# Regrouping the tokens of a second expert FFN in a fused Macaron block: 2, 4, 5 and 5 chunks for 4, 4, 4 and 4

## The chip, the cores and the metric

The kernel runs on one core of a Trainium2 chip. The metric is the device time of one execution in microseconds (us).

## The reference

8192 tokens of 128 channels (32 sequences of 256) pass through three residual steps, all in float32:

```python
x = x + 0.5 * ffn(layernorm(x))
x = x + attention(layernorm(x))
x = x + 0.5 * ffn(layernorm(x))
```

`ffn` sends each token to one of 8 experts, the one with the largest gate logit (`argmax(x @ gate_w.T + gate_b)`). An expert is two layers, 128 to 512 with ReLU and 512 to 128. `attention` has 16 heads of 8 channels. Head h looks only at tokens whose position is h modulo 4, inside a segment of 256 tokens, so that each head has 64 queries and 64 keys in a segment; softmax and the weighted sum follow. The three steps share one set of FFN weights, and no layernorm has a learned scale.

## The kernel before, in words

**Layout.** A chunk is 512 tokens: 128 partitions times R = 4 tokens. There are 16 chunks, each with 4 tiles of 128 tokens, one for each residue modulo 4. `x_sb` holds all tokens on chip.

**An FFN as sorted tiles.** The kernel computes only the chosen expert of each token. For this it sorts: from the logits VectorE finds each token's expert (`pick`, a generator of seven operations), TensorE counts with triangular and all-ones matmuls how many earlier tokens chose the same expert (`rank`), and VectorE turns this into the row of a sorted buffer in HBM (`place_rows`, in `region_row` of the expert). GpSimd scatters each tile of 128 tokens to those rows with one indirect DMA (line 461). Each expert's region is then read back in tiles of 128 rows by SP (`load_rows`, line 389) into a ring of 40 tiles. 64 tiles of tokens need at most 71 sorted tiles (`WORK`), as regions are padded to whole tiles.

**The tile loop** (`experts`). For each of the 71 tiles VectorE normalises the tokens (line 814, `x_stage`, up to four tiles ahead), TensorE transposes them (line 1083) and VectorE copies the result (line 830); TensorE multiplies by the first weights (line 1093), which ScalarE has copied for this tile (line 516); ScalarE applies ReLU (line 498); TensorE multiplies by the second weights two tiles later (line 1104); VectorE adds bias and residual (lines 836 and 844). GpSimd stores the rows to their tokens with an indirect DMA (line 469).

**Groups and lists.** Not all tokens need to be sorted before the first tile starts. `groups` splits an FFN's 16 chunks into four groups; a group is picked, ranked, placed and scattered as a whole. From the counts of a group `list_tiles` makes a list of tiles that are full by then: of n scattered tiles of tokens at least n - 7 tiles are full, and the number is cut to a multiple of 4 (`spans`). In the second FFN the lists made after groups 1, 2 and 3 reach to tiles 24, 40 and 71. SP loads the tiles of a list only when all scatters of its group have landed (`wait_landed`), and for the last list when the padding rows have been stored. `logits` and the like are sized by the largest group, 6 chunks.

**The attention loop.** `attention_step(j)` for j = -3 to 17 is a software pipeline over chunks: in step j TensorE makes q, k, v of chunk j+2, transposes chunk j+3, makes the scores of j+1 (line 1165), transposes the probabilities of j (line 1176), multiplies them with v (line 1209). VectorE divides the result of chunk j-1 by the sum (lines 886 and 888, `attended`), takes layernorm statistics of chunk j-2 (line 633), and subtracts the maxima of chunk j+1 (lines 911 and 913). GpSimd adds the attended rows of a chunk to `x_sb` (line 446, `add_attended`), and VectorE's statistics of that chunk wait for this addition (`x2_ready`).

**Routing of the second FFN inside the attention loop.** Let `seen` be the number of chunks up to the end of a group. The logits are taken and the variance computed in step seen+1, the reciprocal and three operations of `pick` follow in step seen+2, the rest of `pick` in seen+3, `rank` (TensorE) and `place_rows` (VectorE) in seen+4. ScalarE takes the square root (`deviation`, line 485) in step at+chunks+1, with a table load before it and another before the next exponential. The list of group 1 is made in three portions in the steps seen+4 to seen+6. The list of group 2, and everything of group 3 after its variance and logits, is spread over the tiles of the FFN; TensorE ranks group 3 at tile 12.

**The order on each queue** is written out by hand. For GpSimd it is `pool_order`: per FFN the scatters of groups 0, 1 and 2, then `ahead` = 14 stores (second FFN), the scatters of group 3, the other stores. Up to `UNDER_WAY` = 3 of these DMAs may be in flight; each issue waits for the landing of the third before it. `attended_ahead` says before which item of that order which chunks' attended rows are added. With t counted from the first scatter of group (1,0), it is chunks 0 to 7 at t = 0, chunk 8 at 4, then one chunk every fourth item, chunk 15 at 32, which is the first scatter of group (1,2). `tiles_ahead_of` holds an item back until ScalarE has finished a number of tiles, two tiles for each three items. SP's order is: loads of list 1, of list 2, the padding rows, loads of list 3.

Of the kernel before, what the change touches and what calls it, by code (L numbers as in the profile page):

```python
# [52 lines left out]
def macaron_kernel(nc, x, w_qkv, b_qkv, gate_w, gate_b, w1, b1, w2, b2, consts, out):  # L53
# [4 lines left out]
    CHUNKS = TOKENS // (P * R)  # L58
# [1 line left out]


    groups = {(0, 0): (0, 2), (0, 1): (2, 4), (0, 2): (6, 6), (0, 3): (12, 4),
              (1, 0): (0, 4), (1, 1): (4, 4), (1, 2): (8, 4), (1, 3): (12, 4)}
    phases = list(groups)
    phase_no = {k: i for i, k in enumerate(phases)}
    LAST = 3
# [76 lines left out]
    pool_no = {item: q for q, item in enumerate(pool_order)}  # L143

    def tiles_ahead_of(q):
        f = int(q >= len(pool_order) // 2)
        k = q - pool_no["rows", (f, 2), 0]
        return f, max(2 * k // 3 - (7, 4)[f], 0)  # L150

    seen = sum(groups[1, 0]) + 4
    row = pool_no["rows", (1, 0), 0]
    attended_ahead = {row: range(seen), **{row + 4 * (c - seen + 1): (c,) for c in range(seen, CHUNKS)}}


    RANK_TILE = (1, 12)  # L160
# [23 lines left out]
    with ExitStack() as ctx:  # L184
        def sb(name, shape, dt=F32):
            return ctx.enter_context(nc.sbuf_tensor(name, shape, dt))
# [68 lines left out]
        rows = {k: sb(f"rows_{k[0]}{k[1]}", [P, groups[k][1] * R], U32) for k in phases}  # L255
# [164 lines left out]
        def _(pool):  # L420
# [28 lines left out]
            for q, item in enumerate(pool_order):  # L449
                for c in attended_ahead.get(q, ()):  # L450
                    add_attended(c)
                f, tiles = tiles_ahead_of(q)
                if tiles:
                    pool.wait_ge(relu_done, f * WORK + tiles)
                if item[0] == "rows":
                    _, k, t = item
                    if t == 0:
                        pool.wait_ge(routed, phase_no[k] + 1)
                    if q >= UNDER_WAY:
                        pool.wait_ge(landed[q % UNDER_WAY], 16 * (q // UNDER_WAY))  # L460
                    pool.indirect_dma_start(  # L461
                        out=sorted_rows, out_offset=bass.IndirectOffsetOnAxis(ap=rows[k][:, t:t + 1], axis=0),
                        in_=x_sb[:, groups[k][0] * R + t, :], in_offset=None).then_inc(landed[q % UNDER_WAY], 16)
                else:
                    _, f, i = item
                    s = ring(f, i)
                    pool.wait_ge(y_ready if f == 0 else y_summed, number(f, i) + 1)
                    pool.wait_ge(landed[q % UNDER_WAY], 16 * (q // UNDER_WAY))
                    pool.indirect_dma_start(  # L469
                        out=(x1, out)[f], out_offset=bass.IndirectOffsetOnAxis(ap=tile_no[:, s, :], axis=0),  # L470
                        in_=y_rows[:, s, 0:(OUT_W, D)[f]], in_offset=None, bounds_check=TOKENS - 1,
                        oob_is_err=False).then_inc(landed[q % UNDER_WAY], 16)
# [808 lines left out]
```

## Time and profile before

| | us |
|---|---|
| median of 3 runs | 498.88 (498.12 to 501.45) |
| the profiled execution | 497.29 |
| its span, first to last instruction | 495.5 |
| TensorE busy | 425.6 (86%) |
| ScalarE busy | 349.1 (70%) |
| VectorE busy | 316.7 (64%) |
| GpSimd busy | 275.4 (56%) |

The span is that of one execution; 1.8 us of its time lie outside it. Busy times are sums over the whole span, and the four stages (routing of the first FFN, first FFN, attention, second FFN) differ in what holds them. In the profile PE is TensorE, DVE VectorE, ACT ScalarE, POOL GpSimd, SP the engine that issues most loads. L461 is line 461 of the kernel. "Idle before <- X" names who ended a wait. The granted clock is a share of TensorE's full 2.4 GHz; 0.50 is the lower level, 1.2 GHz.

### The profile page before, as it was taken

To read this page: it belongs to the slowest core of one execution; us is meant where nothing else is said; L and a number is where in the kernel's file an instruction comes from. 1 tells how busy PE (TensorE), PEld (TensorE's weight loads), DVE (VectorE), ACT (ScalarE), POOL (GpSimd) and SP (SyncE) were. 2 spreads that over 40 slices of the span, in tenths; PEclk is the share of its full clock that TensorE was granted. 3 is DMA by queue.
4 is the path that set the end of the run, shared out by engine and by line. 5 is a ranking of instruction groups with operands and counts; after the bars stand their busy time and mean duration, and the time that the engine had idled before them with its cause. 6 is when DMAs were issued, how large, how long until landed. Compare 5 with 4: busy or idle time off the path is not lost.

```text
span 495.5 us, 13248 instructions
## 1 busy us (share of the span) xinstructions
PE 425.6 (86%) x3914; PEld 403.2 (81%) x3914; DVE 316.7 (64%) x1214; ACT 349.1 (70%) x988; POOL 275.4 (56%) x304
## 2 busy tenths in 40 slices
PE   2899549999999999928789878876799999999994
PEld 1899539899999999925677666755799999999994
DVE  0646767666666666514788899897486855555551
ACT  0422128858888888607999979763598888888881
POOL 2037777767777767520000038376677777677654
PEclk9999999989999999955899898865699999999998
DMA  8981142253433211158000001011524135321100
GB/s 229 333 233 56 58 131 70 87 159 104 118 98 92 72 39 47 37 136 223 1 1 2 2 20 53 24 52 48 160 87 129 54 95 151 101 72 42 40 30 17
DMA packets 53124, 43.38 MB, mean 88 GB/s; under 512 B 9629, under 2 KB 47778, under 8 KB 52928
## 3 DMA queue, kind: packets, MB, share of 16 engines
q1 hardware_dynamic: 43696, 24.41, 18.6%
q0 software_dynamic: 8640, 17.52, 10.6%
q8 instruction: 35, 0.57, 0.5%
q10 hardware_dynamic: 720, 0.60, 0.4%
q14 instruction: 33, 0.27, 0.2%
HBM read 23.82 MB, written 19.62 MB: 88 GB/s over the span
## 4 chain that ended last, share of the span: by engine, by line
PE 63%; DMA 10%; DVE 9%; POOL 6%; issue 5%; ACT 4%; SPq 1%; ACTq 0%; POOLq 0%; DVEq 0%
PE classes L1104 23%; PE bank L1093 16%; PE classes L1093 8%; DMA sorted_rows<-x_sb,rows 7%; POOL sorted_rows L461 6%; PE bank L1083 3%; PE bank L1141 3%; PE bank L1039 2%; DVE probs L913 2%; DVE row_max L911 2%; PE classes L1049 2%; PE classes L1165 2%; PE bank L1209 1%; DMA bqkv_sb<-in_b_qkv 1%; PE bank L1176 1%
## 5 line engine op out<-in xcount | busy, mean ns | idle before, releaser
L461 POOL DMA_INDIRECT sorted_rows<-x_sb,rows x128 | 124.5, 972 | 82.6 <-DVE rows L738 39.1
L1104 PE MATMUL classes<-w_sb,hT 128*128 x1136 | 150.3, 276 | 0.5 <-DVE y_rows L844 0.5
L1104 PEld LDWEIGHTS classes<-w_sb,hT 128*128 128x128 f32 x1136 | 138.5, 193 | 0.7 <-issue 0.7
L498 ACT ACTIVATE hT<-bank,stage_w 128x128 f32<-128x128 f32 x380 | 108.4, 369 | 36.1 <-PE bank L1093 35.6
L1093 PE MATMUL bank<-xT,stage_w 128*128 128x128 f32 x760 | 104.3, 282 | 0.3 <-DVE xT L830 0.3
L1093 PEld LDWEIGHTS bank<-xT,stage_w 128*128 128x128 f32 x760 | 96.3, 199 | 0.6 <-issue 0.6
L516 ACT ACTIVATE stage_w<-w_pack 128x516 f32 x142 | 91.5, 648 | 0.4 <-issue 0.4
L830 DVE COPY xT<-bank 128x128 f32<-128x128 f32 x142 | 41.1, 291 | 75.2 <-PE bank L1083 74.3
L469 POOL DMA_INDIRECT out_x<-y_rows,tile_rows x71 | 70.5, 994 | 32.5 <-issue 10.3
L469 POOL DMA_INDIRECT x<-y_rows,tile_rows x71 | 70.5, 994 | 29.9 <-DMA x<-y_rows,tile_rows 10.5
L498 ACT ACTIVATE hT<-classes,stage_w 128x128 f32<-128x128 f32 x188 | 53.7, 369 | 21.0 <-PE classes L1093 20.8
L814 DVE TENSOR_SCALAR x_stage<-tile_rows 128x128 f32<-128x128 f32 x142 | 51.2, 364 | 7.4 <-DMA tile_rows<-sorted_rows 7.3
L1083 PE MATMUL bank<-cst,x_stage 128*128 128x128 f32 x142 | 39.5, 281 | 18.3 <-DVE x_stage L814 17.1
L844 DVE SCALAR_TENSOR_TENSOR y_rows<-classes,residual 128x128 f32<-128x128 f32 x142 | 41.4, 291 | 19.9 <-PE classes L1104 7.3
L1093 PE MATMUL classes<-xT,stage_w 128*128 128x128 f32 x376 | 50.7, 279 | 0.2 <-issue 0.2
L1093 PEld LDWEIGHTS classes<-xT,stage_w 128*128 128x128 f32 x376 | 46.6, 195 | 0.6 <-issue 0.6
L446 POOL TENSOR_TENSOR x_sb<-x_sb,attended 128x128 f32<-128x128 f32 x16 | 7.3, 455 | 70.2 <-DVE attended L888 70.0
L490 ACT ACTIVATE xc_T<-bank 128x512 f32<-128x512 f32 x32 | 19.6, 617 | 37.0 <-PE bank L1039 37.0
L836 DVE SCALAR_TENSOR_TENSOR residual<-w_pack,tile_rows 128x128 f32<-128x128 f32 x142 | 40.7, 287 | 3.5 <-issue 1.4
L1039 PE MATMUL bank<-cst,x_sb 128*128 128x128 f32 x128 | 30.3, 385 | 8.9 <-DMA x_sb<-x 8.9
L1083 PEld LDWEIGHTS bank<-cst,x_stage 128*128 128x128 f32 x142 | 20.9, 147 | 18.6 <-issue 17.3
L1039 PEld LDWEIGHTS bank<-cst,x_sb 128*128 128x128 f32 x128 | 23.7, 218 | 10.8 <-issue 9.8
(115 smaller groups left out, 545.1 us busy)
## 6 DMA issues: line engine op xcount, KB each, us to landing
tile_rows<-sorted_rows SPq DMA_DIRECT2D x142, 68.0 KB
x_sb<-x SPq DMA_DIRECT2D x16, 268.0 KB, 5.2
x_sb<-in_x SPq DMA_DIRECT2D x16, 256.0 KB, 5.5
w_pack<-in_w SPq DMA_DIRECT2D x1, 2048.0 KB, 9.6
w_sb<-in_w SPq DMA_DIRECT2D x1, 2048.0 KB, 12.0
sorted_rows<-x_sb,rows POOLq DMA_INDIRECT x128
sorted_rows<-filler SPq DMA_DIRECT2D x17, 68.0 KB, 3.6
x<-y_rows,tile_rows POOLq DMA_INDIRECT x71
```

Of the source, the lines that this page charges most:

```text
L461: pool.indirect_dma_start(out=sorted_rows, out_offset=bass.IndirectOffsetOnAxis(ap=rows[k][:, t:t + 1], axis=0), in_=x_sb[:, groups[k][0] ...
L469: pool.indirect_dma_start(out=(x1, out)[f], out_offset=bass.IndirectOffsetOnAxis(ap=tile_no[:, s, :], axis=0), in_=y_rows[:, s, 0:(OUT_W, ...
L498: last = nc.scalar.activation(hT[:, n % HIDDEN, c, :], bank[n % HIDDEN][:, c * P:(c + 1) * P], ACT.Relu, bias=stage_w[:, n % WEIGHT_SLOTS, ...
L516: nc.scalar.activation(stage_w[:, n % WEIGHT_SLOTS, :], w_pack[:, bass.ds(expert[i], 1), 0:STAGED], ACT.Copy).then_inc(w_staged, 1)
L814: nc.vector.tensor_scalar(x_stage[:, n % DEEP, :], tile_rows[:, s, 0:D], tile_rows[:, s, C_MEAN:C_MEAN + 1], tile_rows[:, s, C_RSTD:C_RSTD ...
L830: nc.vector.tensor_copy(xT[:, n % DEEP, :], bank[6 + n % 2][:, 0:P]).then_inc(xT_copied, 1)
L836: nc.vector.scalar_tensor_tensor(out=residual[:, n % 3, :], in0=w_pack[:, bass.ds(expert[i], 1), STAGED:PACK], scalar=0.5, in1=tile_rows[: ...
L844: nc.vector.scalar_tensor_tensor(out=y_rows[:, s, 0:D], in0=bank[4 + n % 2][:, 0:D], scalar=0.5, in1=residual[:, n % 3, :], op0=ALU.mult, ...
L1039: last = nc.tensor.transpose(bank[stream_bank(n)][:, r * P:(r + 1) * P], x_sb[:, c * R + r, 0:D], ident)
L1083: nc.tensor.transpose(bank[6 + n % 2][:, 0:P], x_stage[:, n % DEEP, :], ident).then_inc(xT_done, 1)
L1093: last = nc.tensor.matmul(bank[n % HIDDEN][:, c * P:(c + 1) * P], stage_w[:, w, c * P:(c + 1) * P], xT[:, n % DEEP, :], start=True, stop=True)
L1104: last = nc.tensor.matmul(bank[4 + n % 2][:, 0:D], hT[:, n % HIDDEN, c, :], w2_sb[:, bass.ds(expert[i], 1), c, :], start=(c == 0), stop=(c ...
```

## The change

The second FFN's groups are (0, 2), (2, 4), (6, 5), (11, 5) and not four groups of 4 chunks (first chunk, number of chunks). So the steps of the attention loop in which each group is routed change (`seen` is 2, 6 and 11 and not 4, 8 and 12), the scatters of groups 0 to 3 are 8, 16, 20 and 20 and not 16 each, and the lists reach to tiles 16, 36 and 71. The table of additions is written out anew, and the second FFN's items of GpSimd's queue are counted from its first store, not from its first scatter of group 2, when they are held back. The first FFN stays as it is.

```diff
-              (1, 0): (0, 4), (1, 1): (4, 4), (1, 2): (8, 4), (1, 3): (12, 4)}
+              (1, 0): (0, 2), (1, 1): (2, 4), (1, 2): (6, 5), (1, 3): (11, 5)}
...
     def tiles_ahead_of(q):
         f = int(q >= len(pool_order) // 2)
-        k = q - pool_no["rows", (f, 2), 0]
+        k = q - pool_no[("rows", (0, 2), 0) if f == 0 else ("out", 1, 0)]
         return f, max(2 * k // 3 - (7, 4)[f], 0)
...
-    seen = sum(groups[1, 0]) + 4
-    row = pool_no["rows", (1, 0), 0]
-    attended_ahead = {row: range(seen), **{row + 4 * (c - seen + 1): (c,) for c in range(seen, CHUNKS)}}
+    attended_ahead = {pool_no["rows", (1, 0), 0] + t: chunks for t, chunks in {
+        0: range(6), 4: (6,), 8: (7, 8, 9), 12: (10,), 16: (11,), 20: (12,), 24: (13, 14), 28: (15,)}.items()}
```

With the new groups item 8 is the first scatter of (1,1), item 24 the first of (1,2) and item 28 its fifth.

## Rows read from the trace of the kernel before

**Rows 1.** Windows of whole stretches: length, busy us of each engine (instructions), granted TensorE clock, DMA share, GB/s.

```profile
253.81:286.30 32.49, 28.71 (x381) 22.94 (x380) 28.16 (x90) 31.36 (x86) 2.26 (x5) 0.95 0.01 3
...
286.30:337.55 51.25, 39.70 (x515) 31.82 (x513) 46.19 (x153) 38.92 (x97) 30.36 (x35) 0.81 0.12 40
...
356.00:495.00 139.00, 132.29 (x1197) 132.09 (x1195) 81.77 (x316) 113.41 (x345) 93.25 (x95) 0.99 0.26 76
```

**Rows 2.** Chain of waits, end of the attention: start us, us, what.

```profile
342.35 2.27 DMA sorted_rows<-x_sb,rows
...
346.87 1.90 DMA tile_rows<-sorted_rows
```

**Rows 3.** Timeline of VectorE: start us, us, line, operation, tiles, shapes, count, idle before.

```profile
337.55 0.29 DVE L888 TENSOR_TENSOR attended<-bank,inv_sum 128x128 f32<-128x128 f32 x1
...
340.12 0.29 DVE L938 COPY att_T<-bank 128x128 f32<-128x128 f32 x1 [1.50 <-PE bank L1187]
...
344.71 0.17 DVE L738 CAST rows<-rows_f 128x16 uint32<-128x16 f32 x1
...
344.80 0.86 DVE L633 BATCH_NORM_STATS2 stats_sb<-x_sb 128x6 f32<-128x128 f32 x4
...
346.41 0.28 DVE L678 TENSOR_TENSOR raw<-classes,raw_x 128x128 f32<-128x128 f32 x1
...
348.80 1.20 DVE L814 TENSOR_SCALAR x_stage<-tile_rows 128x128 f32<-128x128 f32 x4 [2.10 <-DMA tile_rows<-sorted_rows]
...
390.28 0.42 DVE L772 TENSOR_TENSOR chosen<-reached 128x256 f32<-128x256 f32 x1
```

**Rows 4.** Timeline of VectorE, the additions of v in two steps.

```profile
290.58 0.91 DVE L932 TENSOR_TENSOR v_pairs<-qkv,bqkv_sb 64x64 f32<-64x64 f32 x4
...
297.18 1.34 DVE L932 TENSOR_TENSOR v_pairs<-qkv,bqkv_sb 64x64 f32<-64x64 f32 x4
```

**Rows 5.** Timeline of TensorE: chunk 15's transposes, a rank, two transposes in the FFN.

```profile
337.90 1.97 PE L1176 MATMUL bank<-cst,probs 128*128 128x128 f32 x8 [2.50 <-DVE attended L888]
...
342.49 1.03 PE L1069 MATMUL classes<-onehot,ones 128*128 128x120 bf16 x15
...
415.41 0.27 PE L1083 MATMUL bank<-cst,x_stage 128*128 128x128 f32 x1
...
417.31 0.27 PE L1083 MATMUL bank<-cst,x_stage 128*128 128x128 f32 x1
```

**Rows 6.** Timeline of GpSimd: scatters, an addition and stores of the second FFN.

```profile
320.92 0.98 POOL L461 DMA_INDIRECT sorted_rows<-x_sb,rows  x1 [6.41 <-DVE rows L738]
...
325.72 0.46 POOL L446 TENSOR_TENSOR x_sb<-x_sb,attended 128x128 f32<-128x128 f32 x1
...
345.17 0.98 POOL L461 DMA_INDIRECT sorted_rows<-x_sb,rows  x1 [1.37 <-DVE rows L738]
...
365.61 0.96 POOL L461 DMA_INDIRECT sorted_rows<-x_sb,rows  x1 [0.30 <-DMA sorted_rows<-x_sb,rows]
...
385.56 0.96 POOL L461 DMA_INDIRECT sorted_rows<-x_sb,rows  x1 [0.30 <-issue]
...
405.96 0.96 POOL L461 DMA_INDIRECT sorted_rows<-x_sb,rows  x1 [0.30 <-issue]
```

**Rows 7.** Timeline and window of the first FFN at tile 16.

```profile
91.90 1.08 POOL L461 DMA_INDIRECT sorted_rows<-x_sb,rows  x1 [0.31 <-DMA sorted_rows<-x_sb,rows]
...
95.70 0.27 PE L1083 MATMUL bank<-cst,x_stage 128*128 128x128 f32 x1
...
98.53 0.35 DVE L814 TENSOR_SCALAR x_stage<-tile_rows 128x128 f32<-128x128 f32 x1 [4.12 <-DMA tile_rows<-sorted_rows]
...
98.94 0.33 PE L1083 MATMUL bank<-cst,x_stage 128*128 128x128 f32 x1 [1.17 <-ACT hT L498]
...
103.43 1.06 PE L1104 MATMUL classes<-w_sb,hT 128*128 x8
...
99.80:103.40 3.60, 3.60 (x17) 3.60 (x18) 2.24 (x11) 0.00 (x0) 2.79 (x3) 0.53 0.62 166
```

## The prediction

> **What bounds the kernel now.** I read the split of the span into stretches first [rows 1]. From 356 us to the end TensorE is busy 132.3 of 139.0 us, with GpSimd's last stores behind it: the second FFN is a row of 71 tiles at one every 1.90 us (two transposes in [rows 5]), and what starts it later or interrupts it is paid in full. The attention before it is a loop over 16 chunks. I call the start of chunk j-1's division (the attended rows) T(j). From T(3) = 253.81 to T(8) = 286.30 ScalarE is busy 31.4 of 32.5 us; from T(8) to T(15) = 337.55 it is VectorE, 46.2 of 51.3 us, with the routing of the second FFN among its work; then comes a tail of 11.25 us to the first staged tile at 348.80, in which no engine is near full. The chain of waits says what that tail hangs on [rows 2]: the fourth of the last four row scatters of group (1,1), issued at 342.35 once the attended rows of chunk 14 were added, its landing, SP's load of the tile, then the staging. VectorE was done with its own duties at 346.69 [rows 3], so the loads cost 2.1 us.
>
> **The attention, T(3) to T(15).** Group (1,0) shrinks to 2 chunks, so its statistics, picking and placing run in steps 3 to 6 and not 5 to 8; (1,1) keeps 4 chunks and moves two steps ahead; (1,2) has 5 and moves one ahead. A routing operation over 128 elements takes 0.29 us, over 256 it takes 0.42 [rows 3], so 1.1 ns an element: eleven operations on 64 elements fewer save 0.7 us for (1,0), 32 more cost 0.3 for (1,2), and the list of tiles of (1,1) with 16 slots for 24 saves 0.5 in its eight big operations. Before T(8) the moved work makes VectorE's 28.2 us (busy before T(8)) some 30.0, still under ScalarE's 31.4, so I add 0.2 us of friction. After T(8) VectorE loses the placing of (1,0) and the statistics of (1,1) (1.2 each) and 0.5 of the list, and gains the second half of the picking of (1,2) (1.5, from step 15 into step 14): 46.2 becomes 44.8. With its 5.1 us of idle time unchanged, T(15) comes 1.4 - 0.2 = 1.2 us earlier, at 336.35. The bounds are -4 (idle time halves as well) and +1 us.
>
> ScalarE's square root for group (1,0) and its table loads move from step 5 to step 3; their number stays, before T(8) as after it, so ScalarE's 31.4 and 38.9 us stay.
>
> GpSimd's scatters and additions now run from step 7 on and not from step 9. Where they first ran beside VectorE's four additions of v, those took 1.34 us, against 0.91 in the step before [rows 4]; in four later steps with scatters there are 0.0 to 0.1 us of this. So I take nothing for two steps more. The Trainium skill (GPSIMD Engine Reference, Specifications) has GpSimd's SBUF interfaces shared with VectorE, in contention when a VectorE instruction has two SBUF inputs, as these additions have. If each of the two steps paid the full 0.43 us, the sum would rise by 0.9 us, which speaks against the earlier scatters.
>
> **The tail, from T(15).** Three things change.
> (a) The 21 rank matmuls of (1,2) now stand in step 15, ahead of the transposes of chunk 15. Fifteen of the 16-tile form took 1.03 us at the lower clock [rows 5], the whole about 1.2; 20 tiles have half as many columns again, 1.8. They can start when the picking ends, 0.3 us before T(15), and end at T(15)+1.5; chunk 15's transposes start at T(15)+0.35 now [rows 5], so 1.1 us later. The copy of the transposed attended rows, T(15)+2.57 today [rows 3], becomes T(15)+3.7; the placing ends 1.05 later and GpSimd starts rows (1,2) at T(15)+5.0.
> (b) On GpSimd's queue the addition of chunk 15 stands behind the first four of those rows. In the same pattern the addition came 4.80 us after the first row and took 0.46 [rows 6]. So chunk 15 is added at T(15)+10.3. VectorE waits there for its statistics, and behind that wait are the variance, the logits of the last group and the staging of tiles 0 to 3, for which TensorE waits. From those statistics to the end of the logits it took 1.89 us (344.80 to 346.69): staging at T(15)+12.2, against 11.25 now.
> (c) The scatters of (1,1) end with the addition of chunk 12 and four more rows, before T(15), and SP needs only 16 tiles for them; the 2.1 us of waiting on loads go, but (b) takes their place. The placing of (1,2) also leaves step 16, where it was hidden or is now behind (b).
> Staging starts at 336.35 + 12.2 = 348.55: -0.25 us. The bounds: -2 if the lower clock lifts in step 15, +1.5 if the rank matmuls press fully.
>
> **The second FFN.** The rank of the last group has 20 tiles and not 16: 1.8 us for 1.2 at the lower clock, so about 0.3 more at the full one, less a little for the shorter gaps: 0.2. Routing work on VectorE grows by some 0.03 us an operation, under its own idle time (81.8 us busy of 139). The release of stores is looser by some 11 tiles, but stores and rows run back to back today, so they are held by GpSimd, not by that release: nothing.
> What does change is the deadline of the last list. It starts at tile 36 and not 40, and its 20 rows must all have landed first. I follow GpSimd's queue [rows 6]:
> - first row of (1,2) at 336.35 + 5.0 = 341.35; chunk 15's addition between; fifth row at 341.35 + 4.80 + 0.63 = 346.8.
> - 15 more rows. They cost 1.265 us each at best (4.80 us for the four, less the little before the addition, is nearly that) and 1.363 in the block from 345.17 to 365.61, which ran against loads of 24 tiles. Those loads are over by then, so 1.265: the last at 365.8.
> - 14 stores: from the last row of (1,2) to the first of (1,3) it is 385.56 - 365.61 = 19.95 now: 385.7. Their tiles and the routing are ready at 383.
> - 19 more rows at the present pace of this block, (405.96 - 385.56)/15 = 1.36: the last at 411.5.
> - from the last scatter's issue to the staging: 348.80 - 342.35 = 6.45 us in the second FFN, 98.53 - 91.90 = 6.63 in the first [rows 7]. I take 6.5; TensorE's transpose follows 0.41 later: 418.4.
> TensorE wants the transpose of tile 36 at 417.31 today [rows 5], with 0.2 more for the rank and 0.25 less for the start 417.25. It comes 1.15 us late; now tile 40 is wanted four tiles (7.6 us) later and its rows are there 12 us ahead.
> The price of being late stands in the first FFN, at tile 16 [rows 7]. The transpose came at 98.94, 1.34 us behind the rhythm (95.70 + 1.90); the output matmuls of the next tile waited for VectorE, which had stood at the staging with the earlier outputs behind it; and the clock fell, to 0.53 of full speed for 3.6 us. By 103.43 TensorE was 3.8 us behind (95.70 + 2 x 1.90 + 0.11 is where those matmuls belong), so 2.5 on top of the lateness. Here: 1.15 + 2.5 = 3.65 us. If the clock stays up, 1.9 of the 3.65 (half of 3.6 us at the lower level) are not paid; that is a rival below.
> Tile 16, the start of the second list, is safe: its last row at 365.8 gives a transpose by 372.7, and it is wanted at 417.31 - 20 x 1.90 = 379.3. At the end GpSimd's stores are some 5.6 us further behind at tile 14; today they catch up ten tiles before the end and would do so just in time, helped by the stall: nothing.
>
> **Sum.** -0.25 + 0.2 + 3.65 = +3.6 us against the profiled execution's own 497.29: 500.9. The median of the three runs is 1.6 us above that execution, which would make it 502.5; I take the middle, 501.7. About 1% (5 us) is what a measurement of this kernel can tell from no change; the forecast is within it.
>
> **Rivals.**
> 1. No stall. If the last block runs at 1.265 us a row, its last row starts at 409.7 and the transpose is ready at 416.6, before 417.25: -0.05 us, about 498. For it: the pace of other rows; against it: both FFNs show landing waits in such a block.
> 2. A short wait with the clock kept: 3.6 - 1.9 = +1.7 us, about 500. Against it is the first FFN's stall, the one case in this trace.
> 3. Slower. GpSimd's queue from the fifth row of (1,2) to the last of (1,3) is 49 intervals; 0.03 us more each makes tile 36 2.6 us late and the sum +5.1. The block 345.17 to 365.61 has just that pace. With that and one more landing wait: +6.5, about 504.5. It decides from a last row issued later than 413 us.
> 4. Faster. The 3.7 us of TensorE's clock at its lower level in the tail and the first tiles come back because the steps are more even, T(15) gains 3 instead of 1.2, and there is no stall: -6, about 492.5. For it: the stretch from 286 us on has a mean clock of 0.81 with idle gaps left by heavy steps; against it: TensorE has the same hole before the first tile.
> That the change does nothing is excluded: it alters which rows each list needs.
>
> **Chances.** Forecast 0.35, no stall 0.25, short wait 0.12, slower 0.20, faster 0.08. Slower by over 1%: 0.20 x 0.9 and 0.15 of the forecast, 0.23; faster by over 1%: 0.08; within: 0.69. The range leaves out most of case 4 and the far end of case 3: 496.0 to 507.0.
>
> **What would show it.** T(15) near 336.3; the addition of chunk 15 at T(15)+9.8 with VectorE idle ahead of its last statistics; no wait of the first staging on loads; last row of (1,3) at 411.5; a wait of the staging of tile 36 on its load and TensorE at half clock for some 3.6 us behind it. Wrong if tile 36 is staged on time, if the lists of (1,2) stall tile 16, or if T(15) moves by more than 4 us.

## The result, and the profile after

Over ten runs of each kernel the changed one takes 505.94 us (median) and the one before 498.50: a ratio of 1.014 (1.010 to 1.018), or some 7 us. Two later measurements of the same changed kernel, beside new runs of the one before, gave 1.008 (1.005 to 1.011) and 1.006 (1.003 to 1.010), so 3 to 4 us; by their medians it is 4.5 and 4.7 us. (Executions over 1.5% above a kernel's fastest are left out of the ratios, so a ratio can lie below that of the medians.) The profiled execution takes 498.61 us with a span of 496.8, only 1.3 us over before's 495.5.

Where these 1.3 us come from is read from the same windows as [rows 1], cut at the changed kernel's T(3), T(8), T(15), its first staging, and the stretch behind tile 36's transpose. Columns: length, busy us of TensorE, its weight loads, VectorE, ScalarE and GpSimd, granted clock, DMA share, GB/s.

```profile
254.15:286.97 32.82, 26.60 (x388) 21.43 (x396) 29.88 (x101) 30.44 (x81) 7.40 (x11) 1.00 0.04 11
286.97:334.22 47.25, 37.48 (x500) 30.12 (x488) 44.34 (x147) 39.12 (x99) 21.47 (x26) 0.86 0.12 38
334.22:346.72 12.50, 5.92 (x67) 5.18 (x65) 5.87 (x28) 3.28 (x6) 6.53 (x8) 0.64 0.32 92
417.20:420.60 3.40, 3.34 (x18) 3.32 (x18) 1.74 (x8) 0.00 (x0) 2.79 (x3) 0.56 0.61 174
```

ScalarE is still the busiest engine of the first window (30.44 of 32.82 us) and VectorE of the second. VectorE's work between T(8) and T(15) fell from 46.19 to 44.34 us and the stretch from 51.25 to 47.25. The last window shows part of the loss: 3.4 us with TensorE's clock near its lower level in the middle of the tile loop. The 1.3 us add up from four stretches: T(1) comes 1.2 us earlier (241.73 for 242.97), T(1) to T(15) is 2.1 us shorter, the tail to the first staging 1.25 longer, and the stretch from TensorE's first to its last transpose 3.4 longer.

VectorE's timeline, to set beside [rows 3] and [rows 4] (start us, us, line, operation; in brackets the idle time before it and who ended that):

```profile
284.23 1.35 DVE L932 TENSOR_TENSOR v_pairs<-qkv,bqkv_sb 64x64 f32<-64x64 f32 x4
...
310.69 1.22 DVE L932 TENSOR_TENSOR v_pairs<-qkv,bqkv_sb 64x64 f32<-64x64 f32 x4
...
334.22 0.29 DVE L888 TENSOR_TENSOR attended<-bank,inv_sum 128x128 f32<-128x128 f32 x1
...
344.53 0.87 DVE L633 BATCH_NORM_STATS2 stats_sb<-x_sb 128x6 f32<-128x128 f32 x4 [3.83 <-POOL x_sb L446]
...
346.72 1.11 DVE L814 TENSOR_SCALAR x_stage<-tile_rows 128x128 f32<-128x128 f32 x4 [0.22 <-DVE raw L678]
...
416.13 0.57 DVE L814 TENSOR_SCALAR x_stage<-tile_rows 128x128 f32<-128x128 f32 x1 [4.72 <-DMA tile_rows<-sorted_rows]
```

GpSimd's, to set beside [rows 6]: the first row of (1,2), the addition of chunk 15, the last row of (1,2), the first and last of (1,3).

```profile
339.23 0.98 POOL L461 DMA_INDIRECT sorted_rows<-x_sb,rows  x1 [4.19 <-DVE rows L738]
...
344.04 0.46 POOL L446 TENSOR_TENSOR x_sb<-x_sb,attended 128x128 f32<-128x128 f32 x1
...
363.66 0.96 POOL L461 DMA_INDIRECT sorted_rows<-x_sb,rows  x1 [0.31 <-DMA sorted_rows<-x_sb,rows]
...
384.27 0.97 POOL L461 DMA_INDIRECT sorted_rows<-x_sb,rows  x1 [0.30 <-issue]
...
409.22 0.96 POOL L461 DMA_INDIRECT sorted_rows<-x_sb,rows  x1 [0.30 <-DMA sorted_rows<-x_sb,rows]
```

TensorE's, around tile 36, and the last transpose of the stage:

```profile
412.70 0.27 PE L1083 MATMUL bank<-cst,x_stage 128*128 128x128 f32 x1
...
416.75 0.47 PE L1083 MATMUL bank<-cst,x_stage 128*128 128x128 f32 x1 [2.00 <-DVE x_stage L814]
...
417.28 2.07 PE L1104 MATMUL classes<-w_sb,hT 128*128 x8
...
420.66 1.06 PE L1104 MATMUL classes<-w_sb,hT 128*128 x8
...
483.11 0.27 PE L1083 MATMUL bank<-cst,x_stage 128*128 128x128 f32 x1
```

The last statistics of the attention wait 3.83 us for GpSimd's addition of chunk 15, which has four scatters ahead of it. The first staging no longer waits for a load. At tile 36 the chain is last scatter, landing, load, staging, transpose: a transpose every 1.90 us up to 412.70, then one 2.15 us late, then output matmuls at half speed (2.07 for 1.06 us). The output matmuls that follow the transpose at 412.70 start at 412.81; those that start at 420.66 are two tiles on and belong at 412.81 + 2 x 1.90 = 416.61. So TensorE is 4.05 us behind.

### The profile page after: what moved, and what is told of

It is laid out like the page before. It is cut to its first block, busy times and chain, and to the rows that moved or that the text cites. A ratio compares the mean times of both kernels' runs of the same rounds, so it can differ in the third digit from the quotient of the medians.

```text
span 496.8 us, 13244 instructions
## 1 busy us (share of the span) xinstructions
PE 422.8 (85%) x3914; PEld 400.8 (81%) x3914; DVE 315.9 (64%) x1214; ACT 349.7 (70%) x988; POOL 275.1 (55%) x304
## 4 chain that ended last, share of the span: by engine, by line
PE 55%; DMA 13%; DVE 9%; ACT 7%; POOL 7%; issue 6%; SPq 1%; ACTq 0%; POOLq 0%; DVEq 0%
PE classes L1104 21%; PE bank L1093 14%; DMA sorted_rows<-x_sb,rows 10%; PE classes L1093 7%; POOL sorted_rows L461 6%; PE bank L1083 3%; DVE probs L913 2%; PE bank L1141 2%; PE bank L1039 2%; DVE row_max L911 2%; PE classes L1049 2%; ACT k_by_head L558 1%; DMA bqkv_sb<-in_b_qkv 1%; PE bank L1176 1%; ACT probs L565 1%
## 5 line engine op out<-in xcount | busy, mean ns | idle before, releaser
L1039 PE MATMUL bank<-cst,x_sb 128*128 128x128 f32 x128 | 29.3, 375 | 9.8 <-DMA x_sb<-x 9.0
```

What stands on the lines that cost most here:

```text
L1039: last = nc.tensor.transpose(bank[stream_bank(n)][:, r * P:(r + 1) * P], x_sb[:, c * R + r, 0:D], ident)
```

## The experiments

One table carries most of the comparisons. It cuts each profiled span at four marks: T(1) and T(15) (VectorE's `attended` at line 888), the first staging, and TensorE's first and last transpose of the tile loop (line 1083). "Last scatter" is the issue of the last row of (1,3). All in us. A row e3 is the run with that number in its name; e1 and e9 are the changed kernel, e5 computes with the groups of before.

| | T(1) to T(15) | to the staging | first to last transpose | last transpose to end | last scatter | ratio to before (95%) |
|---|---|---|---|---|---|---|
| before | 94.58 | 11.25 | 132.36 | 13.7 | 405.96 | |
| changed | 92.49 | 12.50 | 135.79 | 13.7 | 409.22 | 1.0139 (1.0095 to 1.0183) |
| e1 | 92.48 | 12.48 | 137.90 | 13.7 | 411.35 | 1.0079 (1.0050 to 1.0108) |
| e9 | 96.48 | 12.39 | 135.18 | 13.7 | 416.10 | 1.0060 (1.0026 to 1.0095) |
| e2 | 95.28 | 12.33 | 132.67 | 16.5 | 410.78 | 1.0045 (1.0017 to 1.0072) |
| e3 | 92.57 | 8.65 | 142.06 | 13.7 | 412.71 | 1.0105 (1.0059 to 1.0151) |
| e4 | 97.96 | 12.49 | 141.90 | 13.7 | 421.12 | 1.0160 (1.0112 to 1.0209) |
| e5 | 95.22 | 11.31 | 132.12 | 13.7 | 409.11 | 1.0015 (0.9981 to 1.0050) |
| e6 | 95.53 | 9.95 | 131.45 | 16.2 | 411.65 | 0.9973 (0.9930 to 1.0016) |
| e7 | 94.05 | 10.67 | 138.87 | 13.7 | 414.80 | 1.0052 (1.0010 to 1.0093) |
| e8 | 90.63 | 8.77 | 138.91 | 13.7 | 411.33 | 1.0029 (0.9993 to 1.0066) |
| e10 | 99.18 | 9.95 | 131.78 | 15.1 | 411.84 | 0.9963 (0.9933 to 0.9993) |
| e11 | 94.69 | 9.94 | 131.44 | 16.3 | 406.50 | 0.9956 (0.9925 to 0.9988) |
| e12 | 98.16 | 12.49 | 131.79 | 13.9 | 410.63 | 0.9943 (0.9905 to 0.9980) |

The theory going in: the changed kernel loses at tile 36, because 20 rows and not 16 must land before a list that is wanted four tiles earlier, and this is more than the attention gains. The rivals: the loss is in the attention's tail, or in the new release of GpSimd's items.

### The changed kernel again (e1, e9)

No edit.

> The changed kernel once more, for a second profiled execution beside the timed runs: its median lies 7.0 us above the median of the kernel before (ratio 1.0139), while its profiled execution is only 1.3 us above. Theory (the stall at tile 36, about 4 us, is the cost, and it varies with the landing of the last scatters): this profile shows the stall again, at least as long, 4 to 8 us, and nothing new elsewhere. Rival (a second cost that the first profile did not catch, such as a stall at tile 16 or more time at TensorE's lower clock): this profile shows a wait of TensorE above 1 us at another place of the second FFN, or the lower clock in windows where the first profile had the full one.

> The changed kernel on the chip of the next two, for a direct comparison: ratio 1.007 to 1.014 to the kernel before; in the profile a wait of TensorE of 2 to 4 us at tile 36 and the staging 12.5 us behind T(15).

Medians of 503.88 and 503.32 us, 4.5 and 4.7 above those of the kernel before beside them: e1 lies 2.5 us nearer to it than the 7.0 us that were expected from the first measurement, and e9's ratio of 1.0060 is just below the expected 1.007 to 1.014. In e1 tile 36 stalls as in the first profile. TensorE's timeline, and then the window behind the transpose:

```profile
418.84 0.48 PE L1083 MATMUL bank<-cst,x_stage 128*128 128x128 f32 x1 [2.78 <-DVE x_stage L814]
...
419.58 2.07 PE L1104 MATMUL classes<-w_sb,hT 128*128 x8 [0.27 <-DVE y_rows L844]
```

```profile
419.50:423.00 3.50, 3.42 (x16) 3.42 (x17) 1.74 (x8) 0.00 (x0) 2.59 (x4) 0.50 0.62 166
```

In e9 it waits 2.41 us, yet the clock stays up (the same two views):

```profile
423.01 0.33 PE L1083 MATMUL bank<-cst,x_stage 128*128 128x128 f32 x1 [2.41 <-DVE x_stage L814]
...
423.92 1.15 PE L1104 MATMUL classes<-w_sb,hT 128*128 x8 [0.58 <-DVE y_rows L844]
```

```profile
423.30:426.90 3.60, 3.02 (x27) 2.99 (x27) 2.97 (x13) 0.90 (x4) 2.69 (x4) 1.00 0.59 163
```

So the stall is there in all three profiled executions of this kernel, and none of them has another wait of TensorE over 0.9 us between the first transposes of the second FFN and the last. The stretch of the transposes is longer than before's by 3.4, 5.5 and 2.8 us, and what differs is how long the wait was and whether the clock fell.

### One part of the change alone (e5) and the change without it (e4)

e5 is the kernel before with the new release of items:

```diff
-        k = q - pool_no["rows", (f, 2), 0]
+        k = q - pool_no[("rows", (0, 2), 0) if f == 0 else ("out", 1, 0)]
```

> The kernel before with the new count for holding back the second FFN's items, and nothing else. Theory (the old count holds scatters only where they run ahead of the tiles; in the kernel before the scatters of (1,2) start 3.6 us ahead of the first staging and none is held): 0 us, ratio 0.997 to 1.003. Rival (the looser release costs by itself): slower by 2 us or more.

499.54 us, ratio 1.0015: nothing, as expected. e4 is the changed kernel with this line taken back.

> Changed kernel with the old count for holding back the second FFN's items on GpSimd's queue. Prediction's reading: GpSimd's issues are never held by this count, so 0 us, ratio to the kernel before 1.010 to 1.018. Rival (the looser release lets stores and scatters collide with other traffic in ordinary executions): it recovers 3 us or more.

508.85 us, 5 us above e1 by the medians and 4 by the ratios. The ratio of 1.016 lies in the expected band, which was drawn around the first measurement, but beside e1 the expectation of no effect failed. GpSimd's timeline of e4, in the rows of (1,2) and at the last of (1,3):

```profile
358.18 0.96 POOL L461 DMA_INDIRECT sorted_rows<-x_sb,rows  x1 [2.27 <-ACT hT L498]
...
361.36 0.96 POOL L461 DMA_INDIRECT sorted_rows<-x_sb,rows  x1 [2.22 <-ACT hT L498]
...
421.12 0.96 POOL L461 DMA_INDIRECT sorted_rows<-x_sb,rows  x1 [0.30 <-DMA sorted_rows<-x_sb,rows]
```

Counted from the first scatter of (1,2), a group of 20 rows reaches items that must wait for ScalarE's first tiles while it is still being scattered. Each held scatter moves all behind it on GpSimd's queue, and tile 36 waits 6.63 us on TensorE. The changed count is worth nothing with the old groups and 4 to 5 us with the new ones.

### The start made earlier (e3)

The addition of chunk 15 is put ahead of the rows of (1,2):

```diff
-        ... 24: (13, 14), 28: (15,)}.items()}
+        ... 24: (13, 14, 15)}.items()}
```

> Changed kernel, but chunk 15's attended rows are added ahead of the first scatter of group (1,2), not behind its fourth. Theory: VectorE's wait of 3.8 us ahead of its last statistics falls below 1 us and the second FFN starts about 3 us sooner, but the scatters end no sooner (0.5 us later), so tile 36 is 3 to 4 us later still against the rhythm and the time changes by less than 1.5 us either way. Rival (the addition is the cost): the time falls by 3 us.

505.42 us, 1.5 above e1 from six runs, which is within the intervals. VectorE's first staging of e3, TensorE and VectorE at tile 36:

```profile
344.52 1.26 DVE L814 TENSOR_SCALAR x_stage<-tile_rows 128x128 f32<-128x128 f32 x4 [0.22 <-DVE raw L678]
...
419.14 0.35 DVE L814 TENSOR_SCALAR x_stage<-tile_rows 128x128 f32<-128x128 f32 x1 [9.64 <-DMA tile_rows<-sorted_rows]
...
419.55 0.48 PE L1083 MATMUL bank<-cst,x_stage 128*128 128x128 f32 x1 [6.69 <-DVE x_stage L814]
```

The staging comes 8.65 us behind T(15) and not 12.50: 3.85 us won. TensorE reaches tile 36 that much earlier and waits 6.69 us there. From first to last transpose it needs 4.2 us more than e1, so the whole is given back. The tail isn't where the changed kernel loses; an earlier start is worth nothing while the last scatter stays where it is.

### The last scatter made earlier (e2), and both (e8)

The last group is ranked one tile earlier, with two stores fewer ahead of its rows:

```diff
-        ahead = (0, 14)[f]
+        ahead = (0, 12)[f]
...
-    RANK_TILE = (1, 12)
+    RANK_TILE = (1, 11)
```

> Changed kernel, but the last group is ranked at tile 11 and not 12, and 12 stores and not 14 stand ahead of its scatters. Both let the last scatters start some 2.5 us sooner. Theory of the stall: tile 36 was 2.15 us late in the profile, so the wait falls below 0.5 us or goes, the clock stays up, and the time falls by 3 to 4.5 us, ratio to the kernel before about 1.005. Rival (the cost lies elsewhere): the wait goes and the ratio stays at 1.012 to 1.016.

> Changed kernel with chunk 15's addition ahead of the first scatter of (1,2), the last group ranked at tile 11, and 12 stores ahead of its scatters. Theory (the end is the issue of the last scatter plus a constant, 87.6 to 88.9 us in the profiles with a stall): the early start and the early last scatters do not add up; tile 36 is 3 to 4.5 us late, the last scatter is issued no sooner than with the later rank alone, ratio 1.003 to 1.008. Rival (the two gains are independent): 3 us below the kernel with the early rank alone, ratio about 0.998.

e2: 502.14 us, ratio 1.0045, which is 1.7 us under e1 where 3 to 4.5 were expected, and the two intervals overlap. It is the profile that decides: the last scatter is issued 72.5 us behind T(15), where the changed kernel's three profiles have 75.0 to 75.9, and the wait of tile 36's transpose is gone (132.67 us from first to last transpose). So the theory of the stall holds, but the table shows what took its place: the end comes 16.5 us behind the last transpose, not 13.7. GpSimd's last stores in e2:

```profile
491.27 0.98 POOL L469 DMA_INDIRECT out_x<-y_rows,tile_rows  x1 [0.30 <-DMA out_x<-y_rows,tile_rows]
492.56 0.98 POOL L469 DMA_INDIRECT out_x<-y_rows,tile_rows  x1 [0.31 <-DMA out_x<-y_rows,tile_rows]
493.85 0.98 POOL L469 DMA_INDIRECT out_x<-y_rows,tile_rows  x1 [0.30 <-DMA out_x<-y_rows,tile_rows]
495.14 0.98 POOL L469 DMA_INDIRECT out_x<-y_rows,tile_rows  x1 [0.30 <-issue]
```

They are 1.29 us apart, while the tiles behind them come every 1.90 us: GpSimd has not caught up. From the first row of (1,2) on it has 111 items where it had 103, and without a stall that is what sets the end. e8, with the start of e3 as well, has the stall again (2.77 us at tile 36) with the end at 13.7, ratio 1.0029, at the lower end of what was expected; its interval takes in 1, and leaves out the 0.998 of two independent gains.

### GpSimd's queue as the bound (e12)

e2 with four of GpSimd's DMAs in flight:

```diff
-    UNDER_WAY = 3
+    UNDER_WAY = 4
```

> The changed kernel with the last ranking one tile earlier (tile 11, 12 stores ahead, as in the earlier run) and four of GpSimd's DMAs in flight where three were. In the run with the earlier ranking alone TensorE had hardly a stall at tile 36 (first to last transpose of the tiles 132.7 us, 132.4 in the kernel before), yet the end came 16.5 us behind the last transpose, and 13.7 in the kernels before and changed: GpSimd's last eight stores ran back to back at 1.29 us. Its queue has nine intervals over 1.5 us between 356 us and the end, 9.9 us above the pace of 1.29, five of them waits of 1 us or so for a landing. Theory, that GpSimd's queue sets the end as soon as the stall is gone: with four in flight these five waits go, the end is back at 13.7 to 14.2 us behind the last transpose, and the time falls by 2 to 3 us against the earlier ranking alone (ratio 1.0045 to the kernel before), to a ratio of 0.998 to 1.001. Rival, that the end hangs on something else or that landings only take longer with four in flight: 16 us and more behind the last transpose, ratio 1.003 to 1.006.

497.02 us, ratio 0.9943, faster than the 0.998 to 1.001 that were expected. Of GpSimd's last five stores the first two and the last:

```profile
486.96 0.98 POOL L469 DMA_INDIRECT out_x<-y_rows,tile_rows  x1 [0.91 <-DVE y_rows L844]
488.75 0.98 POOL L469 DMA_INDIRECT out_x<-y_rows,tile_rows  x1 [0.80 <-DVE y_rows L844]
...
493.11 0.98 POOL L469 DMA_INDIRECT out_x<-y_rows,tile_rows  x1 [0.30 <-issue]
```

The stores wait for VectorE's results again, from 475.58 us on, and the end is 13.9 us behind the last transpose. The first to last transpose takes 131.79 us with no wait at tile 36. So e2 was held by GpSimd's queue. The profile accounts for 3.5 us of the gain over e2 (2.6 at the end, 0.9 between the transposes). The two ratios are 5 us apart, the two medians, each against the kernel before beside it, 3.8 us (2.7 above and 1.1 below); the difference between these figures is within the intervals. The edit loosens GpSimd's queue in the first FFN too. T(1) comes 1.5 us earlier than in e2, but T(1) lies anywhere from 239.7 to 246.2 us in the profiles of this document, so that shows no gain there. And the kernel before was not run with four DMAs in flight: e12's ratio holds the worth of the fourth DMA, and does not say that the changed groups are better than the old ones.

### Other groups (e7; e6, e10, e11)

e7 keeps the first two groups and the early addition of e3, but gives (1,2) six chunks and (1,3) four:

```diff
-              (1, 0): (0, 2), (1, 1): (2, 4), (1, 2): (6, 5), (1, 3): (11, 5)}
+              (1, 0): (0, 2), (1, 1): (2, 4), (1, 2): (6, 6), (1, 3): (12, 4)}
```

> Changed kernel with groups of 2, 4, 6 and 4 chunks (lists to tiles 16, 40 and 71; 8, 16, 24 and 16 scatters). Theory: the stall moves from tile 36 to tile 16, whose 24 scatters start only in step 16: its transpose is ready at 380 to 382.6 and wanted at about 376, so 4 to 6 us late and 2 us or so of clock and backlog on top; the last list is on time. The start is 2 to 3 us sooner. Ratio 1.006 to 1.014. Rival (a late list is never worth more than a microsecond): ratio below 1.

502.51 us, slightly less than expected. The stall went to where the second list begins, tile 16, with 24 rows to land and fewer tiles ahead of it:

```profile
382.65 0.47 PE L1083 MATMUL bank<-cst,x_stage 128*128 128x128 f32 x1 [5.27 <-DVE x_stage L814]
```

e6 and e10 are one kernel with groups of 3, 4, 5 and 4 chunks:

```diff
-              (1, 0): (0, 2), (1, 1): (2, 4), (1, 2): (6, 5), (1, 3): (11, 5)}
+              (1, 0): (0, 3), (1, 1): (3, 4), (1, 2): (7, 5), (1, 3): (12, 4)}
...
-        0: range(6), 4: (6,), 8: (7, 8, 9), 12: (10,), 16: (11,), 20: (12,), 24: (13, 14), 28: (15,)}.items()}
+        0: range(7), 4: (7,), 8: (8,), 12: (9, 10), 16: (11,), 20: (12,), 24: (13,), 28: (14, 15)}.items()}
```

> Changed kernel with groups of 3, 4, 5 and 4 chunks and the additions placed to match (lists to tiles 20, 40 and 71; 12, 16, 20 and 16 scatters). Theory: the last list is wanted four tiles (7.6 us) later and its last scatter is issued 2 to 5 us sooner than with 20 scatters, so tile 40 is on time; group (1,1) has landed before the first staging, and the addition of chunk 15 waits for nothing, so the staging starts 9 to 10 us behind T(15). Ratio to the kernel before 0.992 to 0.997. Rival (more groups routed ahead cost VectorE what they save): ratio 1.00 or above.

> Groups of 3, 4, 5 and 4 chunks once more beside it. Theory (the deadline of the last list and the place of chunk 15's addition are what the change lost by): 3.5 to 6 us below the changed kernel, ratio to the kernel before 0.993 to 1.001, no wait of TensorE at tile 40. Rival (the first comparison was the luck of the chip): within 2 us of the changed kernel.

498.78 and 497.75 us, ratios 0.9973 (just above the 0.997 that was the most expected) and 0.9963. The staging comes 9.95 us behind T(15), TensorE goes from first to last transpose without a wait, and the end hangs on GpSimd's stores (16.2 and 15.1 us). The second ratio's interval lies below 1: this version beats both kernels, the one before by 0.4% and the changed one (e9, same chip) by 5.6 us of median. e11 adds the earlier ranking of e2:

> The same with the last group ranked at tile 11 and 12 stores ahead of its scatters. Theory: tile 40 is on time already, so scatters issued sooner save nothing: within 1.5 us of the kernel with these groups alone. Rival (late scatters cost in executions that the profile does not show): 2 us or more faster.

496.72 us, 1.0 us under e10, which the measurement can't tell from none; the last scatter is issued 69.6 us behind T(15) and not 73.0, and gains nothing, as there was no stall to take away. Its end, 16.3 us behind the last transpose, is GpSimd's. e12 is the fastest by ratio, level with e10 and e11 within the intervals. These groups with four DMAs in flight were not tried.

## Why the prediction was right

The mechanism was as forecast: an early gain in the attention, a later start behind chunk 15's addition, and a stall at tile 36. The size was met less well. The forecast of 501.7 us is 3.2 above the 498.50 of the kernel before; the first measurement's 505.94 is 7.4 above, more than twice as much and past the 1% that the forecast stayed within, though inside its range of 496.0 to 507.0. The two repeats, +3.9 and +3.0 us by their ratios and +4.5 and +4.7 by their medians, lie near the forecast. Part of that is luck, as several terms were off in opposite directions. Step by step:

**The attention.** VectorE's work was forecast at 44.8 us from T(8) to T(15) and 30.0 before T(8); it measures 44.34 and 29.88. T(3) to T(8) grew by 0.33 us (forecast 0.2). T(8) to T(15) shrank by 4.0 us and not 1.4: the work fell by 1.85, and the idle time, forecast unchanged, from 5.1 to 2.9 us, which is the bound that was kept for it. So from T(3) to T(15), the stretch of the forecast, the profile is 3.7 us shorter and not 1.2, near the bound of 4. T(1) to T(3), where the change does nothing, gave some of it back: 12.42 us for 10.84. The difference is in the step from T(2) to T(3), with the granted clock at 0.80 and not 1.00 (changed, then before, the columns as above):

```profile
246.35:254.15 7.80, 7.28 (x82) 6.17 (x82) 4.98 (x16) 6.79 (x17) 0.45 (x1) 0.80 0.00 0
```

```profile
247.67:253.81 6.14, 5.04 (x75) 4.03 (x74) 5.00 (x16) 6.11 (x17) 0.45 (x1) 1.00 0.00 0
```

The whole is -2.1 us. It is not steady: e9 needs 96.48 us from T(1) to T(15) and e8, with the same groups, 90.63. A further 1.24 us of T(15)'s advance in the profile lies ahead of T(1), in stages the change doesn't touch, and is no part of it.

**The additions of v.** In two steps they were lengthened, to 1.35 and 1.22 us from 0.91, against 1.34, 1.01 and 0.97 in three steps before. The same two steps are lengthened in e1 (1.33 and 1.21) and e9 (1.34 and 1.21). The forecast took nothing; it cost 0.15 us more than before. The Trainium skill (GPSIMD Engine Reference, Specifications) has VectorE and GpSimd contend for shared SBUF interfaces where a VectorE instruction has two SBUF inputs. The trace agrees that such additions are lengthened beside scatters, but in two steps of the many with scatters, so the 0.9 us that the forecast set beside it was too much.

**The tail.** All four marks came within 0.3 us: the copy of the transposed rows at T(15)+3.65 (forecast 3.7), the first row of (1,2) at +5.01 (5.0), the addition at +9.82 (9.8), the staging at +12.50 (12.2), with 12.48 and 12.39 in e1 and e9. The wait on loads went and the wait on GpSimd took its place; e3 shows this by taking it away.

**The release of stores.** "Nothing" is right for the kernel as changed. It was costed as looser than today's, and that it is neutral with the old groups e5 confirms. That the new groups need it, for 4 to 5 us, neither the prediction nor the expectation of e4 said.

**GpSimd's queue up to tile 36.** The last row of (1,2) came at 363.66 (365.8), its fifteen intervals at 1.267 us (1.265). The last of (1,3) came at 409.22 (411.5): the start of the queue was 2.1 us ahead, and the 19 intervals took 1.31 us each and not 1.36, while the stores between the two groups took 20.6 us and not 19.95. With T(15) later, e1 and e9 show 411.35 and 416.10.

**The stall.** Forecast 1.15 us late and 2.5 on top, 3.65 together; measured 2.15 late and 1.9 on top, 4.05. The staging behind the last scatter took 416.13 - 409.22 = 6.9 us and not 6.5, and TensorE was ready 2.6 us earlier. The clock term was right in the profile after and in e1; e9 is what rival 2 described. So each of them is a case of the same kernel, and the +2.8 us of e9 between the transposes is what a kept clock leaves.

**The end.** "Helped by the stall: nothing" holds: in the changed kernel the stores wait for the tiles from 479.76 us on, the eighth from the end, and the end is 13.7 us behind the last transpose, as before. But rival 1, without a stall, was priced at 498 with this term left at nothing, and e2 puts it at 2.8 us. The stall and GpSimd's queue are two bounds that lie close together; taking away one leaves most of the other. A no-stall case would have ended at some 501, almost at the forecast.

**The sum.** Over the three profiles of the changed kernel, against before and e5: T(1) to T(15) 93.8 for 94.9, the tail 12.46 for 11.28, the transposes 136.3 for 132.2, so -1.1, +1.2 and +4.1: +4.2 us, against -1.2, +0.95 and +3.85 forecast.

**What stays open** is why the first ten runs lay at +7 us and the repeats at +3 to +4, with the first profile at +1.3; the intervals of the first measurement and of e1 overlap, that of e9 only touches it. The profiles show two things that vary between executions: the length of the stall with its clock (2.8 to 5.5 us), and the attention (4 us). Nothing shows which of them the first ten runs had more of.

## What to carry to other kernels

When work is regrouped behind a queue, follow the queue item by item to the last item that each consumer needs, and set that time against the consumer's rhythm: an earlier start with the same last landing is given back (e3). Then ask what bounds the end if the stall weren't there: the same queue, with eight items more, did (e2), and a fourth transfer in flight took it away, worth 4 to 5 us (e12). A count that holds items back is tied to the sizes of the groups, so its effect alone, with the old sizes (e5), says nothing of what it is worth with the new ones (e4).

## What was not expected of the hardware

**A short wait and the clock.** Waits of TensorE of 2.00 and 2.78 us in the tile loop were followed by about 3.5 us at the lower clock, one of 2.41 us in e9 was not, with the same instructions around it. The length of the wait didn't decide it. In the runs with other edits the clock fell behind every such stall: 0.50 behind waits of 6.69 (e3) and 6.63 us (e4), 0.59 behind one of 5.27 (e7), 0.66 behind one of 2.77 (e8). The Trainium skill (TensorE: Matmul & The Clock Gate, What's actually happening) says that the number of matmuls which run at the lower level varies between runs of one kernel; these three executions agree, behind a stall and not at a start.

**The lower clock inside the attention.** In some executions one or two steps of the attention are 2.5 to 3 us longer, and which ones differs. In e4 and e12 they are those from T(5) to T(6) and from T(10) to T(11), in e10 it is T(7) to T(8). In e6 it is the step from 307.67 to 317.96, 10.3 us for 7.4 in e10, which is the same kernel. TensorE is busy almost throughout, at 0.59 of the full clock in this part of it:

```profile
306.50:313.20 6.70, 6.55 (x59) 5.50 (x56) 3.35 (x14) 3.59 (x11) 0.45 (x1) 0.59 0.01 4
```

In this step TensorE is the busiest engine and no longer VectorE or ScalarE. Between the three executions of the changed kernel the attention is the largest difference that the profiles show: 4.0 us, where the transposes differ by 2.7. It bears on the old groups too: in e5 the step from T(3) to T(4) takes 7.54 us at a clock of 0.78, and 6.12 at 1.00 in the kernel before.

**Landing waits of scatters and stores.** With three in flight, six of e2's nine intervals over 1.5 us from 356 us on ended on a landing, with waits of 0.56 to 1.63 us; towards the end they come every 11 to 12 us (449.84, 461.30, 473.03). With four in flight (e12) no interval over 1.5 us ended on a landing.
